# Condition step on pairs of batches in 64-row tiles, lo parts and bias rows on GpSimd, new orders

### What is the reference?

```python
x = x + attn(cond(x, itok, weights, fside))        # attn: 16 heads of 16, softmax, output product
x = x + ffn(cond2(x, Wg, Wu, Wd, Ag..Bd, itok))    # cond2: gated product with adapters; ffn: gated, fwht

def cond(x, subjects, weights, bias):               # x: (32, 32, 256)
    w = weights[subjects]                           # one 32x32 matrix for each of the 32 batches
    b = bias[subjects]
    return einsum('bct,bcd->bdt', x, w) + b[:, :, None]

def attn(x):                                        # each of the 32 batches by itself
    q, k, v = split(x @ W_qkv + b_qkv, 3)
    att = softmax(where(causal, q @ k^T / 16, -inf))
    return (att @ v) @ W_out + b_out

def lora_linear(x, W, A, B):                        # gate, up and down each
    return x @ W + (x @ A[itok]) @ B[itok]
```

### What was edited?

The condition step works on pairs of batches: the block-diagonal tile holds two slots of 32 instead of four, and each 128-row product becomes products of 64-row, 64-column tiles, the even and the odd pair of slots into two places (two banks for each chunk in the first half, two halves of two banks in the second). Its second half follows the first query product. The weights of the keys come first in the stream, the second half of x is loaded behind the first three weight tiles, and the zero-tile products before the first keys go. All lo parts of weights, the bias rows and the key biases are made on GpSimd; the causal, identity and Hadamard copies on ScalarE. The index is compared as integers. The orders of all engines through the attention and the first gate and up products, and the banks, are new.

```diff
-W_Q, W_K, W_V, W_OUT, W_GU = 0, 1, 2, 3, 4
+W_K, W_Q, W_V, W_OUT, W_GU = 0, 1, 2, 3, 4
...
-SOURCES = ([(PACKED_AT[n], 1, COLS) for n in range(W_GU)]
+SOURCES = ([(PACKED_AT[n], 1, COLS) for n in (1, 0, 2, 3)]
...
-KEEP_WARM = 7
...
-        cond_blk = prob[1][:, 0:2].rearrange("p i r k -> p (i r k)").rearrange("p (g j d) -> p g j d", j=SLOTS, d=T)
+        cond_blk = prob[1][:, 0:1].rearrange("p i r k -> p (i r k)").rearrange("p (g f d) -> p g f d", f=2, d=T)
...
+        def conditioned_tiles(s, c):
+
+            return [("xc", 0, c), ("xd", 0, c)] if s == 0 else [("xc", 1, 0), ("xc", 1, 1)]
+
+        def conditioned_part(s, c):
+
+            low, high = (TILES[name][0] for name in conditioned_tiles(s, c))
+            at = s * c * (HT // 2)
+            pair = all_banks[:, low:high + 1:high - low, at:at + HT // 2]
+            return pair.rearrange("p h (g k) -> p g h k", g=GROUPS)
+
+        def by_slot_pair(ap):
+            return ap.rearrange("p (g h k) -> p g h k", g=GROUPS, h=2)
...
+            sp.dma_start(x_slot[1], x_slots[:, GROUPS:2 * GROUPS, :]).then_inc(x_loaded[1], 16)
...
             def conditioned(s, c):
-                ps = claim("xc", s, c)
                 pe.wait_ge(blk_made, s + 1)
                 pe.wait_ge(x_loaded[s], 16)
+                for name, half_, m in conditioned_tiles(s, c):
+                    if s == 0 or c == 0:
+                        claim(name, half_, m)
                 for g in range(GROUPS):
-                    pe.matmul(ps[:, g * P:(g + 1) * P], x_slot[s][:, g, c * P:(c + 1) * P],
-                              cond_blk[:, s * GROUPS + g], start=(g == 0), stop=False, skip_group_check=True)
+                    for u in range(2):
+                        for h in range(2):
+                            ps = tile(*conditioned_tiles(s, c)[h])
+                            rows_, at = slice(64 * h, 64 * h + 64), (s * c * GROUPS + g) * 2 * T
+                            pe.matmul(ps[64 * u:64 * u + 64, at:at + 2 * T],
+                                      x_slot[s][rows_, g, c * P + 64 * u:c * P + 64 * u + 64],
+                                      cond_blk[rows_, s * GROUPS + g], start=(s * c == 0 and g == 0), stop=False,
+                                      skip_group_check=True)
 
             def conditioned_bias(s, c):
                 pe.wait_ge(ones_made, 1)
                 pe.wait_ge(fbias_made, s + 1)
-                full(pe.matmul(tile("xc", s, c)[:, :], ones[:, :], fbias[:, s * BH:(s + 1) * BH, :], start=False,
-                               stop=True, skip_group_check=True), "xc", s, c)
+                of_half = fbias[:, s * BH:(s + 1) * BH, :].rearrange("n (g h j) d -> n h g (j d)", g=GROUPS, h=2)
+                for h, name in enumerate(conditioned_tiles(s, c)):
+                    ps = tile(*name)[:, s * c * (HT // 2):(s * c + 1) * (HT // 2)]
+                    last = pe.matmul(ps, ones[:, :], of_half[:, h], start=False, stop=True, skip_group_check=True)
+                    if s == 0 or c == 1:
+                        full(last, *name)
+
+            def wait_conditioned(s, c):
...
             def projected(name, n, s, m):
                 w = weights(n)
                 ps = claim(name, s, m)
                 for c in range(DC):
-                    wait_read(pe, "xc", s, c)
+                    wait_conditioned(s, c)
...
             conditioned_bias(0, 0)
             conditioned(0, 1)
             conditioned_bias(0, 1)
-            for _ in range(KEEP_WARM):
-                pe.matmul(tile("k", 0, 0)[:, :], warm[:, 0:P], warm[:, :], start=True, stop=True)
             key(0, 0)
             query(0, 0)
+            conditioned(1, 0)
+            conditioned(1, 1)
+            conditioned_bias(1, 0)
+            conditioned_bias(1, 1)
             key(0, 1)
-            conditioned(1, 0)
             scores(0, 0)
-            conditioned_bias(1, 0)
-            conditioned(1, 1)
-            conditioned_bias(1, 1)
+            key(1, 0)
             query(0, 1)
-            key(1, 0)
+            key(1, 1)
             scores(0, 1)
             query(1, 0)
             v(0, 0)
-            key(1, 1)
+            scores(1, 0)
             v(0, 1)
-            scores(1, 0)
-            values(0, 0)
             query(1, 1)
             v(1, 0)
+            values(0, 0)
+            v(1, 1)
             values(0, 1)
             scores(1, 1)
             project(0, 0, 0, 1)
             project(0, 1, 0)
             project(0, 1, 1)
-            v(1, 1)
...
-            for s in range(HALVES):
-                act.dma_start(x_slot[s], x_slots[:, s * GROUPS:(s + 1) * GROUPS, :]).then_inc(x_loaded[s], 16)
+            act.dma_start(x_slot[0], x_slots[:, 0:GROUPS, :]).then_inc(x_loaded[0], 16)
+
+            def constants():
+                act.wait_ge(matrix_loaded, 16)
+                act.activation(had[:, :], matrix[:, 0:P], ACT.Copy).then_inc(had_made, 1)
+                act.wait_ge(ident_summed, 1)
+                act.activation(ident_bf[:, :].rearrange("p (a r) -> p a r", r=T), ident_rows[:, :].unsqueeze(1)
+                               .to_broadcast([P, SLOTS, T]), ACT.Copy).then_inc(ident_made, 1)
+
+            act.wait_ge(const_loaded, 16)
+            act.activation(causal_bf[:, :, :], const[:, C_CAUSAL:C_CAUSAL + T].unsqueeze(1)
+                           .to_broadcast([P, 16, T]), ACT.Copy).then_inc(causal_made, 1)
...
             def conditioned_hi(s, c):
-                wait_full(act, "xc", s, c)
-                act.activation(act_hi[:, c, half(s)], tile("xc", s, c)[:, :], ACT.Copy).then_inc(xc_hi_made, 1)
+                for name in conditioned_tiles(s, c):
+                    wait_full(act, *name)
+                done = act.activation(by_slot_pair(act_hi[:, c, half(s)]), conditioned_part(s, c), ACT.Copy)
+                if s == 0:
+                    free(done, "xc", s, c)
+                else:
+                    done.then_inc(xc_hi_made, 1)
 
...
-            split_weights(W_Q)
             split_weights(W_K)
             conditioned_hi(0, 0)
+            conditioned_hi(0, 1)
+            split_weights(W_Q)
             split_weights(W_V)
-            conditioned_hi(0, 1)
             keys(0, 0, 0, 1)
+            queries(0, 0)
+            constants()
             split_weights(W_OUT)
-            queries(0, 0)
-            keys(0, 1, 0, 1)
-            split_weights(W_GU)
             conditioned_hi(1, 0)
             conditioned_hi(1, 1)
+            split_weights(W_GU)
+            keys(0, 1, 0, 1)
+            exps(0, 0)
+            keys(1, 0, 0, 1)
             queries(0, 1)
-            exps(0, 0, 1)
-            keys(1, 0, 0, 1, 2, 3)
+            keys(1, 0, 2, 3)
+            exps(0, 1)
...
-            def condition_bias(s):
-                b = slice(s * BH, (s + 1) * BH)
-                dve.wait_ge(onehot_n_made, 1)
-                dve.wait_ge(fs_split, 4)
-                dve.tensor_tensor(fbias[:, b], onehot_n[0:BIAS_ROWS, b].unsqueeze(2).to_broadcast([BIAS_ROWS, BH, T]),
-                                  f32(fs_both[:, :]).unsqueeze(1).to_broadcast([BIAS_ROWS, BH, T]), ALU.mult)\
-                   .then_inc(fbias_made, 1)
-
-            def weights_lo(n):
-                at = n % PLACES * COLS
-                dve.wait_ge(w_hi_made, n + 1)
-                dve.tensor_tensor(w_lo[:, at:at + COLS], raw[:, n % STAGES, :], f32(w_hi[:, at:at + COLS]),
-                                  ALU.subtract).then_inc(w_lo_first, 1)
+                                  .to_broadcast([P, GROUPS, 2, T]),
+                                  slot_of_pair.unsqueeze(1).unsqueeze(3)
+                                  .to_broadcast([P, GROUPS, 2, T]), ALU.mult).then_inc(blk_made, 1)
 
             def conditioned_lo(s, c):
-                dve.wait_ge(xc_hi_made, DC * s + c + 1)
-                free(dve.tensor_tensor(act_lo[:, c, half(s)], tile("xc", s, c)[:, :],
-                                       f32(act_hi[:, c, half(s)]), ALU.subtract), "xc", s, c)
-
-            def constants():
-                dve.tensor_tensor(k_bias[:, :, :], const[:, B_K:B_K + DC].unsqueeze(2).to_broadcast([P, DC, 4]),
-                                  four.unsqueeze(1).to_broadcast([P, DC, 4]), ALU.mult).then_inc(k_bias_made, 1)
-                dve.tensor_copy(causal_bf[:, :, :], const[:, C_CAUSAL:C_CAUSAL + T].unsqueeze(1)
-                                .to_broadcast([P, 16, T])).then_inc(causal_made, 1)
...
+            batch_onehots()
             condition_product(0)
             condition_sum(0)
-            batch_onehots()
             condition_blocks(0)
-            condition_bias(0)
-            weights_lo(W_Q)
             condition_product(1)
             conditioned_lo(0, 0)
-            weights_lo(W_K)
             conditioned_lo(0, 1)
-            constants()
+            identity_rows()
             condition_sum(1)
             condition_blocks(1)
+            row_masks()
             keys(0, 0, 2, 3)
```

(235 more changed lines are left out.)

3 lines of the change are left out of this document (removed), and 23 rows, old and new, of the table EARLY_BANKS.

### What does the profiler show before the change?

How to read it: one execution, slowest core, us unless ns; L and a number is a source line. 1 busy time by engine, 2 the same in 40 slices (tenths; PEclk the granted TensorE clock), 3 DMA queues, 4 the chain that set the end, 5 groups by cost and what they waited for, 6 DMA issues and landing times.

```text
span 212.6 us, 5689 instructions
## 1 busy us (share of the span) xinstructions
PE 206.2 (97%) x2265; PEld 164.8 (78%) x2265; DVE 96.7 (45%) x175; ACT 93.1 (44%) x162; POOL 104.9 (49%) x120
## 2 busy tenths in 40 slices
PE   7799999899999999999999999999999999999994
PEld 3467788588777878787888788788888888888894
DVE  3799998897557973020220300067922222220211
ACT  2356889585957042351450460324666664420000
POOL 4005788269656340827643458002599999440000
PEclk9999999999999999999999999999999999999999
DMA  5950056726430362041210451201011000000211
GB/s 152 393 209 3 5 143 159 208 57 173 116 90 15 91 189 74 0 114 24 62 29 23 122 233 33 69 0 33 19 49 54 0 0 0 0 3 0 99 49 49
DMA packets 16265, 16.68 MB, mean 78 GB/s; under 512 B 1776, under 2 KB 13040, under 8 KB 15984
## 3 DMA queue, kind: packets, MB, share of 16 engines
q1 hardware_dynamic: 15808, 15.26, 23.5%
q10 hardware_dynamic: 432, 1.07, 1.6%
HBM read 15.27 MB, written 1.05 MB: 77 GB/s over the span
## 4 chain that ended last, share of the span: by engine, by line
PE 88%; DVE 3%; DMA 3%; ACT 3%; issue 1%; SPq 0%; ACTq 0%
PE bank L484 25%; PE bank L486 23%; PE bank L488 23%; PE bank L641 8%; DMA raw<-w_stream 3%; PE bank L681 2%; DVE aux_lo L1144 1%; PE bank L558 1%; PE bank L584 1%; ACT k_x L843 1%; PE bank L613 1%; PE bank L503 1%; ACT aux_hi L878 1%; PE bank L539 1%; PE bank L538 1%
## 5 line engine op out<-in xcount | busy, mean ns | idle before, releaser
L1391 POOL TENSOR_TENSOR h_lo<-tmp_b,h_hi 128x512 fp32r<-128x512 f32 x32 | 42.6, 1353 | 40.7 <-ACT h_hi L892 40.7
L484 PE MATMUL bank<-act_hi,w_hi 128*128 128x512 f32 x144 | 52.7, 402 | 0.1
L486 PE MATMUL bank<-act_lo,w_hi 128*128 128x512 f32 x144 | 51.1, 391 | 0.0
L488 PE MATMUL bank<-act_hi,w_lo 128*128 128x512 f32 x144 | 50.9, 389 | 0.0
L1214 DVE TENSOR_TENSOR tmp_b<-bank,tmp_a 128x512 f32<-128x512 f32 x32 | 20.7, 684 | 61.7 <-ACT tmp_a L899 35.7
L1344 POOL TENSOR_TENSOR w_lo<-raw,w_hi 128x512 fp32r<-128x512 f32 x21 | 27.0, 1294 | 20.2 <-ACT w_hi L827 20.2
L484 PEld LDWEIGHTS bank<-act_hi,w_hi 128*128 128x128 f32 x144 | 27.0, 188 | 8.1 <-issue 1.9
L899 ACT ACTIVATE tmp_a<-bank 128x512 f32<-128x512 f32 x32 | 17.3, 592 | 33.0 <-PE bank L641 28.8
L488 PEld LDWEIGHTS bank<-act_hi,w_lo 128*128 128x128 f32 x144 | 27.0, 188 | 5.9
L486 PEld LDWEIGHTS bank<-act_lo,w_hi 128*128 128x128 f32 x144 | 27.0, 188 | 5.1
L892 ACT ACTIVATE h_hi<-tmp_b 128x512 fp32r<-128x512 f32 x32 | 19.7, 632 | 19.9 <-DVE tmp_b L1214 19.9
(11 more groups left out here) (98 smaller groups left out, 252.0 us busy)
## 6 DMA issues: line engine op xcount, KB each, us to landing
raw<-w_stream SPq DMA_DIRECT2D x24, 256.0 KB, 3.5
b_own<-w_stream SPq DMA_DIRECT2D x32, 128.0 KB, 3.0
k_x<-x_slots ACTq DMA_DIRECT2D x2, 512.0 KB, 6.7
resid<-x_feat SPq DMA_DIRECT2D x1, 1024.0 KB, 8.1
tmp_a<-w_t SPq DMA_DIRECT2D x1, 1024.0 KB, 4.8
out_feat<-tmp_b SPq DMA_DIRECT2D x3, 256.0 KB, 2.1
a_down_raw<-w_stream SPq DMA_DIRECT2D x1, 512.0 KB, 3.9
b_down<-w_stream SPq DMA_DIRECT2D x32, 16.0 KB, 2.0
```

Of the source, the lines that this page charges most:

```text
L484: pe.matmul(ps[:, :], w[0], x_hi, start=start, stop=False)
L486: pe.matmul(ps[:, :], w[0], x_lo, start=False, stop=False)
L488: last.append(pe.matmul(ps[:, :], w[1], x_hi, start=False, stop=stop))
L1391: pool.tensor_tensor(lo, tmp_b[:, n % 4, :], f32(hi), ALU.subtract).then_inc(prod_split, 1)
```

### How long did it take before?

| | |
|---|---|
| median of 3 runs | 214.09 us (214.02 to 214.77) |
| the profiled execution's own time, its span | 214.37 us, 212.6 us |
| TensorE busy | 206.2 us, 97% |
| VectorE, ScalarE, GpSimd busy | 96.7, 93.1, 104.9 us |
| granted TensorE clock | 0.999 |
| TensorE busy in 0 to 5, 5 to 10, 10 to 15 us | 3.79, 3.57, 4.88 us |
| VectorE busy in the same stretches | 1.72, 3.74, 4.97 us |

### What was predicted before the run?

TensorE was taken as the bound from about 12 us to the end. Gains of 1.85 + 0.8 + 0.8 = 3.45 us, less 0.3 for new waits, gave 210.9 us, between 209.4 and 213.0.

### Did it help?

Run time went down by 0.63%.

The kernel with the change takes 213.0 us (median), against 214.12 us for the kernel before in the same comparison: ratio 0.9937, 95% interval 0.9923 to 0.9952, faster by 0.6%; the two medians by themselves differ by 0.5%. One of the five executions of the changed kernel ran at a granted clock of 0.659 and took 289.59 us, and the ratio leaves it out. The span of the profiled execution went from 212.6 to 211.1 us at a granted clock of 1.0 (0.999 before). 210.9 us had been forecast.

A forecast was written before the change was run, and what follows sets the result against it.

The forecast's parts named there:

- TensorE bounds from 12 us on, so start plus work plus holes is the time: Whole kernel from about 12 us: TensorE busy 206.2 of 212.6 us; time is first key product, plus its work, plus new holes.
- 1.85 us from the start: Kernel start: steady key products 2.4 us earlier, less a hole near 0.55 us while the query waits for its GpSimd lo part.
- 0.8 us from shorter condition products: Second half's two condition products, in TensorE's full stretch: 64-row tiles take 0.5 us each instead of 0.89, saving 0.8 us.
- The 0.8 us wait at 41 us goes: TensorE's wait for a lo part before the product at 41.19 us: goes, as VectorE sheds 3.4 us of work and constants.
- 0.3 us for small new waits: Taken off the summed gain: 0.3 us for small new waits caused by the engines' new orders.
- The strongest way to the other side, ScalarE and GpSimd make the probabilities no earlier and a new hole at 35 to 41 us eats the lead: Attention, 35 to 41 us: probabilities come no earlier, a new TensorE hole eats the lead, 214.5 us; slower had chance 0.03.

### Why the prediction named the right direction and more than twice the gain

**The outcome and its cause.** The change made the kernel 0.6% faster, 213.0 us against 214.12 us, and its span 1.5 us shorter. The larger part of the gain is the condition step of the second half: in 64-row tiles it takes TensorE from 13.88 to 15.64 us, 1.76 us with its bias products, where the 128-row form took 2.94 (16.31 to 17.29 and 18.69 to 20.65). That is 1.2 us, at a place that passes every microsecond on: with the passes run twice, the step ended 1.5 us later and the span was 1.5 us longer, and the kernel was back at the time before (ratio 1.0013, interval 0.9999 to 1.0026). The earlier start brought another 1.1 us. Of these 2.3 us TensorE was still 2.0 ahead at 40.7 us, and at the first gate product only 1.1: 0.8 us were given back while it waited for the attention's and the residual's elementwise steps. The lead also depends on the new place of v(1,1), the last value product: the product at 40.7 us, the attention's second chunk into the output, waits for elementwise work and started only 0.46 us earlier than before (41.19), and the 1.5 us of v(1,1) now stand ahead of it. With v(1,1) alone put back behind it, all of the gain was gone (ratio 0.9997). So neither the shorter step nor the new place gives the gain without the other, and their shares do not add up.

**"TensorE bounds from 12 us on, so start plus work plus holes is the time": it held up to 33 us, and not beside the attention.** TensorE's 97% busy hid that the path leaves it around 40 us. In the changed kernel the chain of waits has that side path start with the first chunk's product of probabilities and values (33.23 us), for which ScalarE waited 0.59 us. The product that waits started 7.50 us behind it in the changed kernel and in five runs, whatever TensorE had done earlier or in between:

| what the kernel does otherwise | probabilities by values | product that waits | distance |
|---|---|---|---|
| nothing (the changed kernel) | 33.23 | 40.73 | 7.50 |
| v(1,1) behind the output product | 33.16 | 40.66 | 7.50 |
| condition passes twice | 34.72 | 42.22 | 7.50 |
| zero products back | 33.28 | 40.78 | 7.50 |
| first scores one product earlier | 32.95 | 40.45 | 7.50 |
| the queries' lo part on VectorE | 32.87 | 40.37 | 7.50 |
| one GpSimd operation held back | 33.23 | 40.22 | 6.99 |

TensorE's work ahead of 33 us moves both; v(1,1), between them, moves neither, although the second chunk's product of probabilities and values ran 1.0 us earlier without it. There TensorE was filling time, not setting it. TensorE's steps from 19 to 33 us keep their distances too, so that the side path starts at 33 us and not a little earlier is the chain's reading, and no run separates it.

**"1.85 us from the start": it was 1.1 us. This step failed first.** The forecast was blocks at 7.0 us, both lo parts of the activations at 10.3, steady keys from 9.6, queries from 11.6 (12.09 less 9.6 is 2.5 and not 2.4 us, a slip of 0.1). Measured: 7.42, 11.06, keys from 10.16 with one more wait until 11.12, and queries from 12.28. I had costed operations moved to GpSimd as free beside VectorE. They are not: halved to 256 columns, the block writes took 0.87 and 1.00 us beside GpSimd's bias rows, and 0.51 us in a run where only small GpSimd copies ran beside them. For the first blocks that is 0.36 of the 0.42 us that they were late, and the keys follow them. The queries' lo part took its usual 1.29 us on GpSimd, but started only at 10.94, behind a hi part that ScalarE makes after both hi parts of the activations. With this lo part alone back on VectorE, the second half's condition products started 0.36 us earlier (13.52 instead of 13.88), and so did the product that waits; the span was 0.3 us shorter, while the time, 212.89 us, is not to be told from 213.0. Only there did the second blocks (13.46 us) set the start; in the changed kernel they were there 0.4 us early. With the zero products back, the keys began 0.7 us later and the condition products at 13.91 instead of 13.88, with no difference in time (213.07 us), since without them the earlier keys only run into the wait for the queries' lo part. So leaving the zero products out gained nothing that can be measured, as forecast, but neither did the earlier keys.

**"0.8 us from shorter condition products": right mechanism, 1.2 us measured.** Two products take 64 passes in 1.09 us, near the 1.0 us forecast; before, they took 0.98 and 1.08 us by the steps between starts, and not 0.89 each. That makes 1.0 us. The bias products, which the estimate did not count, took 0.67 us in one row instead of 0.87 in two places: another 0.2. The Trainium skill, TensorEngine Tiling (Array Packing), Overview, names 64x64 tiles as four independent tiles. The trace agrees in kind: a pass of 64 columns follows the last one after 17 ns, where 8 full passes of 128 columns took 0.98 us, which would be some 60 ns for 64 columns (an estimate).

**"The 0.8 us wait at 41 us goes": it stayed, 0.63 us.** The argument was that VectorE sheds over 3 us of work. Its load was not what held the chain. One operation was: the lo part of the attention's first chunk took 1.58 us because a GpSimd operation ran at the same moment (36.59 to 37.64 us). Before, it took 1.82 us, beside lo parts of weights on GpSimd (35.58 to 38.10 us), so the trace of before already showed it. With the GpSimd operation of the changed kernel held back alone, it took 0.75 us, the wait of 0.63 vanished and the span fell by 0.5 us, to 210.6. The Trainium skill, SBUF — State Buffer, in Who interferes with whom, says that a VectorE instruction with two inputs in SBUF contends with a GpSimd instruction that reads SBUF, and that the port pair they share is an exclusive lock. This kernel's trace agrees for the most part: 1.58 less 0.75 is 0.83 us, of the 1.05 us of the GpSimd operation.

**"0.3 us for small new waits": 0.8 us.** v(1,1) had covered the wait for the residual. Ahead of the second chunk's product of probabilities and values, it covers the attention's wait instead, and the residual shows: 0.31 us ahead of the adapters' input, 0.2 us more for that input itself (1.26 us in the chain for 1.03), and 0.13 us behind it, 0.67 of the 0.8. Its new place is still the better one, by 1.2 us.

**"The strongest way to the other side, ScalarE and GpSimd make the probabilities no earlier and a new hole at 35 to 41 us eats the lead": half of it happened.** The product that waits was ready hardly earlier, 0.46 us. No hole grew there because v(1,1) filled it, but the lead was cut behind it. The forecast had it as a rare case with its whole price, and not as a likely part of the sum.

**What stays open.** How much the earlier start is worth without the shorter condition step was not run. Of the 2.3 us of lead, 0.2 are lost on TensorE between 15.6 and 25 us, and this was not followed up. From the first gate product to the end of the span the changed kernel takes 167.05 us, the kernel before 167.41; the lead grows from 1.2 us at 50 us to 1.4 at the adapters' output product near 99 us (99.04 before, 97.61 after), and why is not known.

### What carries over to other kernels?

Before a lead is carried to the end of a kernel, follow it to the next place where the chain of waits leaves the busy engine: here work ahead of the start of that side chain counted in full, work beside it counted for nothing, and a filler that was moved took its cover with it. The chain of waits says where the side chain starts, and runs that shift the work ahead of that point, and the work behind it, test the reading. Work that is moved to GpSimd is costed together with what VectorE does in the same microsecond, and with when its input is made: here both were missed. When a wait is to vanish because an engine has less to do, look first whether an operation in front of it is longer than its own kind elsewhere in the trace: here 1.58 against 0.75 us said where 0.5 us lay.

### What did the runs show of the hardware that was not expected?

A blocked operation looks busy, not idle: the VectorE record of 1.58 us starts at the same 36.61 us as the free one of 0.75 us. GpSimd is held in the same way. In three kernels a lo part of weights on GpSimd started during the same VectorE product of two operands in memory (1.21 us), at 7.55, 7.66 and 7.90 us, and took 2.14, 1.98 and 1.62 us where 1.29 is usual; each time it ended 1.13 to 1.14 us behind the end of the VectorE product. The block writes of 256 columns took 0.87 and 1.00 us beside a GpSimd operation with 512 columns, and 0.51 us beside copies of 64. Twice as many 64-row passes in a row (128) brought an issue gap of 0.29 us that 64 did not have.
